# The last pair's recurrence one group later in its step, and the y transposes behind the down product

## What was changed

The last pair (step 5) gets a table of its own: `kT` with `ek_of` goes from group 0 to 1, the values from 1 to 2, the first scan from 1 to 2, the second from 2 to 3. The reciprocals, y and its addition keep their groups. In every step that has a recurrence, `yT` is issued behind the down product of its slot instead of ahead of it.

```diff
-WKV0 = {"scan_b": 1, "scan_a": 2, "inv0": 3, "inv1": 6, "divided": 7, "y": 8, "stats2": 7}
-WKV1 = {"scan_b": 1, "scan_a": 2, "inv0": 4, "inv1": 4, "divided": 6, "y": 6, "stats2": 6}
+WKV0 = {"kT": 0, "values": 1, "scan_b": 1, "scan_a": 2, "inv0": 3, "inv1": 6, "divided": 7, "y": 8, "stats2": 7}
+WKV1 = {"kT": 0, "values": 1, "scan_b": 1, "scan_a": 2, "inv0": 4, "inv1": 4, "divided": 6, "y": 6, "stats2": 6}
+WKV1_LAST = {"kT": 1, "values": 2, "scan_b": 2, "scan_a": 3, "inv0": 4, "inv1": 4, "divided": 6, "y": 6}
...
-    return WKV0 if m < NPAIR else WKV1
+    return WKV0 if m < NPAIR else WKV1 if m == NPAIR else WKV1_LAST
...
-                if 0 <= p < NPAIR and g == 1:
+                if 0 <= p < NPAIR and g == rec["values"]:
                     with_values(p)
...
-                if 0 <= p < NPAIR and g == 0:
+                if 0 <= p < NPAIR and g == rec["kT"]:
                     ek_of(p)
...
-                    if 0 <= p < NPAIR and g == 0:
+                    if 0 <= p < NPAIR and g == rec["kT"]:
                         kT(p)
...
-                    if 0 <= p < NPAIR and g == QS[m + 1] - QS[m] - 1:
-                        yT(p)
                 if q >= LAG:
                     down(q - LAG)
+                if q < QN and 0 <= p < NPAIR and g == QS[m + 1] - QS[m] - 1:
+                    yT(p)
```

More of the change, by code:

```diff
@@ L722, in _ @@
                     continue
-                p, at = m - 2, routing(m)
+                p, at, rec = m - 2, routing(m), recurrence(m)
                 if m < STEPS - 1 and g == at["norm"]:
```

## What the kernel has to compute

```python
x = x + tanh(g_xattn[0]) * conv_mixer(ctx, ctx, layernorm(x))
x = x + tanh(g_ffn[0]) * experts0(layernorm(x))        # 64 experts, 6 chosen, one shared
x = x + tanh(g_xattn[1]) * wkv(k=layernorm(x), v=ctx)  # a recurrence over 128 rows
x = x + tanh(g_ffn[1]) * experts1(layernorm(x))        # 8 experts, 2 chosen, one shared
```

## The kernel as it stood

| what | before |
| --- | --- |
| time, median of 3 runs | 372.77 us |
| the profiled execution | 371.8 us |
| its span in the profile | 370.0 us |
| TensorE matmul busy (PE) | 336.4 us, 91% |
| VectorE busy (DVE) | 228.2 us, 62% |
| GpSimd busy (POOL) | 226.7 us, 61% |
| ScalarE busy (ACT) | 164.9 us, 45% |
| PE's share of the chain that ended last | 72% |
| VectorE's share of that chain | 14% |

### One profiled run, no edit

The page is one execution under the profiler, slowest core; times in us unless marked ns, Lnnn a source line. Parts: engine busy times, 40 slices in busy tenths (PEclk is TensorE's granted clock), DMA queues, the critical chain, the costliest instruction groups (busy, mean ns, idle before and its releaser), DMA issues.

```text
span 370.0 us, 6833 instructions
## 1 busy us (share of the span) xinstructions
PE 336.4 (91%) x2500; PEld 308.1 (83%) x2500; DVE 228.2 (62%) x451; ACT 164.9 (45%) x276; POOL 226.7 (61%) x219
## 2 busy tenths in 40 slices
PE   0599995799699999999999999998599999999997
PEld 0444443798699999999999999997599999999996
DVE  4599998472842285698769665669337842442344
ACT  1267000436125635872395547762575326432322
POOL 2499997866866536883666775997378434233220
PEclk9999998699699999999999999999899999999999
DMA  6895200603403120312036563120102031123200
GB/s 175 292 430 223 57 3 0 227 8 116 115 7 115 58 59 9 113 47 68 3 94 196 176 211 89 34 82 16 57 17 61 12 103 57 30 56 72 61 28 30
DMA packets 24992, 33.37 MB, mean 90 GB/s; under 512 B 3904, under 2 KB 22272, under 8 KB 24448
## 3 DMA queue, kind: packets, MB, share of 16 engines
q1 hardware_dynamic: 24960, 32.94, 28.8%
HBM read 31.56 MB, written 1.37 MB: 89 GB/s over the span
## 4 chain that ended last, share of the span: by engine, by line
PE 72%; DVE 14%; issue 5%; DMA 3%; ACT 3%; POOL 1%; DVEq 0%; POOLq 0%; ACTq 0%
PE U L864 36%; PE DN L898 20%; PE U L776 4%; PE U L780 4%; PE U L778 4%; PE M L749 3%; DVE eq L1086 2%; PE M L817 2%; DMA taps_with_d<-padded 2%; DVE sil L1125 1%; DVE ek L1188 1%; DMA tz<-taps_with_d 1%; DVE sc L1062 1%; DVE i L1078 1%; DVE xs L1140 1%
## 5 line engine op out<-in xcount | busy, mean ns | idle before, releaser
L864 PE MATMUL U<-xT_hi,w_hi 128*128 128x256 f32 x488 | 129.8, 287 | 0.4 <-DVE av L1136 0.4
L864 PE MATMUL U<-xT_hi,w_lo 128*128 128x256 f32 x488 | 129.0, 285 | 0.0
L531 POOL TENSOR_TENSOR hT_lo<-av,hT_hi 128x512 fp32r<-128x512 f32 x55 | 75.4, 1371 | 60.6 <-ACT hT_hi L699 60.3
L864 PE MATMUL U<-xT_lo,w_hi 128*128 128x256 f32 x488 | 99.2, 285 | 0.0
L864 PEld LDWEIGHTS U<-xT_hi,w_hi 128*128 128x128 f32 x488 | 93.9, 192 | 1.1 <-DVE av L1136 0.5
L864 PEld LDWEIGHTS U<-xT_hi,w_lo 128*128 128x128 f32 x488 | 93.6, 192 | 0.0
L864 PEld LDWEIGHTS U<-xT_lo,w_hi 128*128 128x128 f32 x488 | 76.6, 192 | 0.0
L699 ACT ACTIVATE hT_hi<-av 128x512 fp32r<-128x512 f32 x60 | 37.9, 632 | 76.9 <-PE DN L898 76.8
L1125 DVE TENSOR_TENSOR sil<-G,U 128x512 f32<-128x512 f32 x44 | 30.0, 682 | 61.0 <-PE U L864 60.9
L898 PE MATMUL DN<-w_hi,hT_hi 128*128 128x256 f32 (+1 forms) x248 | 66.7, 291 | 0.9 <-DVE xs L1140 0.8
L898 PE MATMUL DN<-w_lo,hT_hi 128*128 128x256 f32 (+1 forms) x248 | 64.3, 281 | 0.0
(11 more groups left out here) (136 smaller groups left out, 453.1 us busy)
## 6 DMA issues: line engine op xcount, KB each, us to landing
G<-gate_rows SPq DMA_DIRECT2D x136, 64.0 KB, 2.0
w_raw<-in_w SPq DMA_DIRECT2D x4, 1600.0 KB, 16.1
w_raw<-in_w SPq DMA_DIRECT2D x10, 512.0 KB, 4.1
tz<-taps_with_d SPq DMA_DIRECT2D x4, 512.0 KB, 5.6
G<-gate_rows SPq DMA_DIRECT2D x16, 128.0 KB, 3.0
xs<-in_x SPq DMA_DIRECT2D x2, 512.0 KB, 5.1
cr<-in_ctx_rev SPq DMA_DIRECT2D x2, 512.0 KB, 5.8
ct<-in_ctx_t SPq DMA_DIRECT2D x4, 256.0 KB, 4.8
```

Source lines behind the costliest of these rows:

```text
L531: pool.tensor_tensor(hT_lo[:, q % 2], av[:, q % AVR], hT_hi[:, q % 2].bitcast(F32), ALU.subtract).then_inc(hT_lo_ok, 1)
L864: mm = pe.matmul(dst, w[:, col + t * step:col + t * step + P], xp[:, n % 2, t, :], start=(i == 0), stop=(i == len(parts) - 1))
```

## Expected

The prediction took TensorE to bound the kernel where the change acts. Of 5.7 us possible gain, most is given back at the step's end, leaving 0.8 us: 372.77 - 0.8 = 372.0 us, range 370.4 to 374.0.

## On the chip

The edit cost 0.61% of the run time.

The kernel became slower: 374.53 us, the median of five runs (374.01 to 375.79), against 372.73 us in five runs of the kernel before (372.23 to 373.17). The ratio is 1.0061 with a 95% interval of 1.0044 to 1.0078.

A forecast was written before the change was run, and what follows sets the result against it.

The forecast's parts named there:

- The prediction's sum: Whole kernel: TensorE leaves the step about 0.8 us earlier than before, so 372.77 - 0.8 = 372.0 us.
- Gain at the start of step 5: Last pair's transposes moved one group on: the 4.0 us wait and 1.7 us clock loss go, 5.7 us possible gain.
- For the pair before, y comes later by some 0.6 us, which the moved group hides: Pair before the last: its y comes some 0.6 us later, and the moved group hides this.
- VectorE's add of step 5: End of step 5: the add into xs, at 295.45 before, runs near 294.2, with down product and y transposes behind it.
- VectorE's chain would take back most of the gain: End of step 5: VectorE has no gap and hardly comes forward, so most of the 5.7 us is given back.
- the values queued behind the next x's low part: GpSimd, step 5: it takes the next x's low part first; the addition at 275.80 before moves to 278.4.
- The new wait of 3.4 us: End of step 5: the rest of the gain becomes a wait of about 3.4 us ahead of the down product.
- other side: Strongest contrary case: the new wait lowers the clock, 2 us more are lost, 374.0 us; slower was given 0.29.

## Afterwards

### Why the prediction was wrong

**The main cause.** The kernel is slower because the transposes of y were put behind a down product that itself waits for VectorE. With the transposes put back ahead and the last pair's groups moved alone, the kernel took 371.08 us, 0.9963 of the time before. With the transposes late and the groups left where they were it took 375.56 us, 1.0079 of it. Together they took 374.53 us, 1.0061. With the groups moved and the transposes late in steps 2 and 3 only, the kernel took 372.33 us, 0.9989; so the late transposes at the ends of steps 4 and 5 cost 0.72%, or 2.7 us. The prediction's sum had TensorE leaving step 5 some 0.8 us earlier than before; in the profile it left it 2.4 us later (2.67 us, less the 0.31 us by which this profile ran late ahead of the change).

**What the mechanism is.** At the end of steps 4 and 5 the down product opens a new sum, so it must wait until VectorE has added the old one into x, and this add stands in VectorE's queue behind two reciprocals of 3.4 us together. Before, the transposes of y ran inside that wait: at the end of step 4 TensorE waited 1.52 us for y, transposed, and waited 0.18 us more. After, it waited 3.06 us in one piece, then ran the down product, then transposed, and VectorE could add y only then. VectorE takes its queue in order, and the Trainium skill, page "PSUM — Partial Sum Buffer", section "Engine vs sequencer instructions", says so too ("strict FIFO"). The traces agree: the add ran at 296.12 us behind its predecessors without a gap, though its sum had been complete since 290.82 us, when the last down product of step 4 ended.

Behind each of the two waits in one piece (3.06 and 3.10 us) the clock fell to its lower level, and that is the larger part of their price. The down product, the transposes and the up product behind the wait took 6.3 us at each place (from 259.01 and from 297.01 us), and at full clock, in the kernel with the groups moved alone, such products and transposes took 4.7 us. The kernel before had one such place, behind the 4.0 us wait of the last pair's transposes; the change put two in its stead. From 105 us to the end of the profile TensorE was busy 1.7 us longer than before and idle 1.0 us longer.

**Gain at the start of step 5, forecast as up to 5.7 us: right.** Moved alone, the groups won 5.7 us there (TensorE went from 0.99 us late to 4.75 us early), and the half clock behind the 4.0 us wait was gone.

**"For the pair before, y comes later by some 0.6 us, which the moved group hides": this step failed.** Y's addition moved from 258.38 to 261.80 us; 1.10 us of that was there before step 4 began, so the late transposes made it 2.3 us later, not 0.6 us. I had counted the order of the instructions, and took the start of the down product from the trace before. I left out that the add itself could come later (0.7 us here, because the late transposes of the second pair had delayed the third pair's recurrence), and that the clock could fall behind the wait of 3.06 us, so that down product and transposes ran 0.6 us slower. The normalization of the last pair hangs on y's addition, because VectorE takes that pair's statistics behind it. So the whole recurrence of step 5 started late, and TensorE was 3.1 us ahead by group 2 of step 5 where the moved groups alone put it 5.7 us ahead.

**VectorE's add of step 5, forecast at 294.2 us: mis-sized for the same reason.** It ran at 296.12 us, or 295.0 us without the 1.10 us inherited: 0.4 us earlier than before (295.45 us) and not 1.2 us. In the kernel with the groups moved alone it ran at 293.15 us, reckoned alike. That VectorE's chain would take back most of the gain was right. Two rows of GpSimd's timeline in the changed kernel show the part of it that was named, the values queued behind the next x's low part:

```profile
277.94 1.87 POOL L514 TENSOR_TENSOR xT_lo<-xT,xT_hi 128x512 fp32r<-128x512 f32 x1 [1.87 <-ACT xT_hi L654]
279.77 1.18 POOL L538 TENSOR_TENSOR ev<-ek,ct 128x512 f32<-128x512 f32 x1
```

A give-back not named was that the transposes of the next x then waited for ScalarE (0.9 us of lead in the changed kernel, 1.7 us with the groups moved alone).

**The new wait of 3.4 us, and the clock: the "other side" came true.** That side was that the new wait lowers the clock and 2 us more are lost. The wait was 3.10 us, and behind it the granted clock fell: the mean was 0.77 in the stretch from 295 to 300 us, and the four transposes took 1.06 us where they took 0.66 us before. So part of the stretch ran at the lower of the two levels, 1.2 GHz instead of 2.4 GHz. The Trainium skill, page "TensorE: Matmul & The Clock Gate", section "What's actually happening", describes this: a monitor of TensorE's activity halves its clock after idling. The trace agrees in both places of the changed kernel; the last section tells of waits behind which other kernels differed. The time given for that case was 374.0 us, 0.5 us from the measured one. That it came so near is in part luck, since it counted one fall of the clock where there were two, and left out the first two pairs; its chance was set too low, since the trace before had shown the clock fall behind the one long wait in this part. With the wait filled by unused matmuls the clock stayed full and the ratio was 1.0018, so the clock at this one place is about 1.6 us of the loss of 2.3 us; each ratio is known to some 0.2%, so the 1.6 us is rough.

**Left out altogether: the late transposes of the first two pairs.** Y and the next pair's normalized rows share one buffer, so ScalarE may normalize the second pair only when the first pair's y has been transposed. With late transposes the second pair's `kT` (the transposes of its normalized rows) waited 0.53 us, and TensorE fell 0.8 us behind, in every kernel that had them late there, and not in the one with the groups moved alone. In the same way the third pair's normalization came later, and with it VectorE's add at the end of step 4: 0.7 us beyond what was inherited in each traced kernel with late transposes in step 3, against none with the groups moved alone. The prediction looked only at the last two pairs, and put nothing for this; the kernel with the transposes late in steps 2 and 3 only took 0.26% or 1.0 us more than the one with the groups moved alone.

**What stays open.** How the loss at the ends of steps 4 and 5 divides between the serial order and the clock is tested for the second place alone; the first was not filled. There the traces give an estimate: up to group 2 of step 5, the whole change won 2.0 us less than the kernel with the transposes late in steps 2 and 3 only, and some 1.6 us of that is the work that ran longer at the lower clock. Whether the kernel with the groups moved alone would gain more with a full clock at the end of step 5 was not tried; the last section has an estimate.

### What to carry to other kernels

Before moving a small piece of work behind a large one, look at what the large one waits for: work that sat inside a wait comes out behind it, and everything that hangs on it comes later by the wait as well as by the large piece. Two edits made together deserve a sum each, since here one was worth -0.4% and the other +0.8%. A wait of TensorE that gathers in one piece can cost its clock too (here 1.6 us behind a wait of 3.1 us), so price it with and without the clock, and give the case with the lower clock a real chance if the trace already shows one behind a wait of that size.

### What the runs showed of the hardware

The same wait can cost the clock or not. At the end of step 5 the kernel with the groups moved alone waited 2.27 us and then 0.18 us with the four transposes between, and its mean clock from 295 to 300 us was 0.66. The kernel with the groups moved and the transposes late in steps 2 and 3 only waited 2.26 and 0.19 us at the same place, with this stretch:

```profile
295.00:300.00 5.00, 4.81 (x39) 4.60 (x40) 4.14 (x11) 1.23 (x2) 1.53 (x2) 1.00 0.21 70
```

With these equal waits, the first kernel lost 3.3 us at the end of step 5 against the kernel before, and the second 1.75 us; so the lower clock cost about 1.5 us, which is an estimate from one execution of each. And with the late transposes alone, a wait of 2.88 us left the clock at 1.00 in the five microseconds behind it. In these runs such a wait is a risk and not a fixed price. Whether this is why the runs of these two kernels spread over 3 us each (369.66 to 372.64 us and 370.19 to 373.18 us) is not shown: each was profiled once, and the 26 runs of the kernel before spread over 2.5 us as well.
